# Taking the value products' bank one unit sooner in VectorE's order

### What does this kernel compute?

```python
q = _l2norm(q)
k = _l2norm(k)
attn = jnp.einsum('bhnd,bhmd->bhnm', q, k) * temperature
attn = jax.nn.softmax(attn, axis=-1)
out = jnp.einsum('bhnm,bhmd->bhnd', attn, v)
out = out.transpose(0, 2, 1, 3).reshape(B, N, C)
out = out @ proj_w.T + proj_b
...
t = t + _L0_ffn_ref(_ln_t(t), ...)
```

### What was edited?

The copy of a finished bank stands in VectorE's program at the beginning of unit 3 of the next phase, where it stood at the beginning of unit 4. The same constant places all four copies of an image, that of its last phase (in the next image's program) too. What the copy waits for (the count of value products `s_pv`), what it writes and what it releases (`s_o`) are the same, and so are the programs of the other engines.

```diff
 PV_UNITS = [GH * p + at for p in range(UNITS // GH) for at in ((6, 7) if p % (PHASE // GH) == 0 else (5, 7))]
-TAKE_AT = 4
+TAKE_AT = 3
 BANKS = 3
```

### What did one profiled run look like?

One profiled execution on the slowest core, in us unless ns is written; L12 is line 12 of the kernel. 1 busy time (PEld: TensorE's weight loads), 2 busy tenths in 40 slices (PEclk: granted clock), 3 DMA queues, 4 the chain that ended last, 5 costly groups with the idle time before them and its releaser, 6 DMA issues. The chain is left out here.

```text
span 2689.5 us, 58849 instructions
## 1 busy us (share of the span) xinstructions
PE 2451.9 (91%) x18693; PEld 1304.9 (49%) x18693; DVE 1673.7 (62%) x4869; ACT 1768.1 (66%) x2228; POOL 1419.0 (53%) x1137
## 2 busy tenths in 40 slices
PE   4799999999999999999999974999999999999975
PEld 2334334333433333343343222777777777777754
DVE  5657767766776686687678555555555555555522
ACT  2587777778777777777777752555555555555542
POOL 2434534533543554454355323777777777777750
PEclk9799999999999999999999997999999999999988
DMA  4221112212211211221121344444444444444429
GB/s 98 56 60 38 53 44 59 55 45 58 54 45 50 60 49 43 57 56 52 49 57 51 112 139 157 158 153 174 166 154 162 168 165 157 158 178 157 153 84 334
DMA packets 160582, 276.56 MB, mean 103 GB/s; under 512 B 21828, under 2 KB 129844, under 8 KB 150884
## 3 DMA queue, kind: packets, MB, share of 16 engines
q1 hardware_dynamic: 141908, 245.43, 28.4%
q0 software_dynamic: 13392, 27.97, 2.8%
q10 hardware_dynamic: 5056, 0.42, 0.2%
HBM read 174.07 MB, written 49.69 MB: 83 GB/s over the span
## 5 line engine op out<-in xcount | busy, mean ns | idle before, releaser
L818 ACT ACTIVATE probs<-ps_s 128x1024 f32<-128x1024 f32 x1024 | 1007.9, 1024 | 251.9 <-PE ps_s L717 246.0
L1391 POOL TENSOR_TENSOR h_split<-h_f,h_split 128x512 f16<-128x512 f32 x444 | 551.8, 1243 | 237.7 <-ACT h_f L1368 230.4
L730 PE MATMUL ps_o<-probs,v_aug 128*32 128x512 f32 x4096 | 551.2, 611 | 22.8 <-DVE o_sb L844 21.9
L1364 ACT ACTIVATE h_split<-ps_h,packs 128x512 f16<-128x512 f32 x444 | 305.1, 687 | 391.8 <-PE ps_h L1318 386.0
L1318 PE MATMUL ps_h<-m_xn_t,packs 128*128 128x512 f16 x2220 | 553.7, 380 | 0.5 <-DVE m_xn_t L1453 0.5
L1084 POOL TENSOR_TENSOR inv_norm<-sumsq,minus_half 128x16 f32<-128x16 f32 x128 | 376.2, 2939 | 281.6 <-DVE sumsq L1027 281.1
L1332 PE MATMUL ps_y<-packs,h_split 128*128 128x192 f16 x5328 | 511.9, 245 | 0.6 <-POOL h_split L1391 0.6
L1332 PEld LDWEIGHTS ps_y<-packs,h_split 128*128 128x128 f16 x5328 | 453.1, 97 | 105.1 <-POOL h_split L1391 1.0
L717 PE MATMUL ps_s<-stacks_odd 98*128 98x512 f16 x1024 | 301.5, 386 | 26.8 <-ACT probs L818 13.4
L717 PE MATMUL ps_s<-even 98*128 98x512 f16 x1024 | 300.9, 384 | 13.1 <-ACT probs L818 11.2
L1368 ACT ACTIVATE h_f<-ps_h,packs 128x512 f32<-128x512 f32 x444 | 301.7, 679 | 0.0
(11 more groups left out here) (213 smaller groups left out, 2807.4 us busy)
## 6 DMA issues: line engine op xcount, KB each, us to landing
packs<-expert_pack SPq DMA_DIRECT2D x74, 1635.0 KB, 6.7
even<-heads SPq DMA_DIRECT2D x192, 96.0 KB, 2.3
stacks_odd<-heads SPq DMA_DIRECT2D x192, 96.0 KB, 2.3
tile_rows<-sorted_rows SPq DMA_DIRECT2D x37, 400.0 KB
tokens<-in_x_dram SPq DMA_DIRECT2D x17, 768.0 KB, 5.5
y_in<-y_tokens SPq DMA_DIRECT2D x16, 768.0 KB, 8.6
out_dram<-y_out SPq DMA_DIRECT2D x16, 768.0 KB, 6.7
even<-heads SPq DMA_DIRECT2D x128, 48.0 KB
```

The costliest lines, as they stand in the source:

```text
L730: mm = pe.matmul(ps_o[32 * j:32 * j + 32, :], v_aug[:, par, m, g * GH + j, :], probs[:, (GH * p + j) % PRING, i * HALF:(i + 1) * HALF], st ...
L818: act.activation(probs[:, u % PRING, :], ps_s[:, u % 2, :, :].rearrange("p f n -> p (f n)"), ACT.Exp).then_inc(s_probs, 1)
L1364: act.activation(h_split[:, n % HSPLIT, 0, :], ps_h[:, n % HBUF, :], ACT.Gelu, bias=bias1(par, slot, k), scale=1.0 / WSCALE)
L1391: pool.tensor_tensor(h_split[:, n % HSPLIT, 1, :], h_f32[:, n % HBUF, :], h_split[:, n % HSPLIT, 0, :], ALU.subtract).then_inc(s_h, 1)
```

### How long did it take before?

| | us |
|---|---|
| median of 3 runs | 2689.95 (2688.51 to 2692.71) |
| profiled execution, its own time | 2691.2 |
| its span in the trace | 2689.5 |
| PE (TensorE matmuls) busy | 2451.9 (91%) |
| ACT (ScalarE) busy | 1768.1 (66%) |
| DVE (VectorE) busy | 1673.7 (62%) |
| POOL (GpSimd) busy | 1419.0 (53%) |

### Did it help?

The edit hardly moved the run time (-0.41%).

The change takes 2680.26 us (median of 7 runs, 2673.58 to 2684.29) against 2689.36 us before (7 runs, 2688.25 to 2692.71): ratio 0.9959, 95% interval 0.9944 to 0.9973. Some 9 to 13 us are won where 6 were forecast.

What follows compares the result with a forecast made beforehand. The prediction took TensorE to bound the attention part. About 14 images x 0.65 us at the first boundary gave 9 us, cut by a third to 6 us won: 2684 us, 80% range 2677 to 2691.

Steps and rivals of the forecast that it cites:

- TensorE as the limit, and only its gaps to be won: Attention part: TensorE's matmuls are busy 1408.68 of 1505.00 us, VectorE 1049.30; little beyond TensorE's own gaps can be won.
- The first turn, 0.65 us an image, 9 us in all, less a third: First phase boundary: about 0.65 us won, not 1.33, in about 14 images, 9 us; a third off for job-bank waits, 6 us.
- The other three boundaries lose little before and win little.: Phase boundaries other than the first: little time is lost there before the change, so little is won; no size given.
- The loss at turns with nothing to win, the way to 2694 us: Copy delays job-bank evictions at 64 boundaries: 48 x 0.2 = 10 us lost, less 6 won; slower by over 0.2%: chance 0.09.

### Why the prediction held in the time and missed in the place

An image has four phases. At each turn from one to the next TensorE's value products (the softmax weights times v) must wait until VectorE has copied their bank, and a turn's step is the time from the last value products of a phase to the first of the next.

The main cause: with its copy one unit sooner, VectorE gives the bank back in time, and TensorE's steps shorten at three of the four turns: from 6.14 to 5.19 us at the first, of which 0.57 us come back behind it, from 4.34 to 4.23 us at the third and from 3.78 to 3.46 us at the fourth. At the second the step is 3.33 us before and after in nearly all images. In the traces two images without a fall of the clock went from 189.50 to 187.88 us. With the first turn's copy alone moved, the kernel took 2684.34 us (ratio 0.9979, 0.9967 to 0.999), with the second's and third's alone 2687.1 us (0.9982, 0.9973 to 0.9991), with the fourth's alone 2688.67 us (0.999, 0.9981 to 0.9999), with these three together 2680.54 us (0.9965, 0.9954 to 0.9977). At the same mean clock the parts are worth 3.2, 3.8 and 3.6 us, in sum 10.6, and all together 10 to 11.

- **TensorE as the limit, and only its gaps to be won.** Right for the direction: its waits for the copied bank fell from 21.9 to 0.8 us, and two images without a change of clock went from 189.50 to 187.88 us. But VectorE, called loaded only for some units and with time to spare on average, sets the time around the first turn: with 0.8 us an image of its routing work left out, the changed kernel took 2669.44 instead of 2680.26 us.
- **The first turn, 0.65 us an image, 9 us in all, less a third.** The gain of the step was undersized: it took 5.19 instead of 6.14 us, 0.95 us won. The forecast had TensorE's transposes, which wait for a bank that VectorE now clears behind the copy, start 0.7 us later; they started 0.45 us later, 3.42 instead of 2.97 us behind the last value products. The give-back was undersized too. Two units later TensorE waits 0.53 us for an eviction by VectorE which didn't come earlier, and what is left is 0.33 us an image. The forecast kept 6 / 14 = 0.43 us, close, as the two errors nearly cancel. That VectorE's lateness caps this turn was shown by placing its copy behind the two evictions of its unit, the other turns as before: TensorE's waits for the bank fell to 3.0 us and those evictions weren't delayed, yet the kernel took 2688.17 us against 2691.03 us, 2.9 us won in place of the 17 us of removed waits. And with 0.8 us an image of VectorE work left out ahead of this turn all of it came off the time: 10.8 us, against 0.8 us x 13 images = 10.4.
- **"The other three boundaries lose little before and win little."** This step failed. They give more than the first: 9.5 us by the medians, 7.3 us at the same clock, with 18.6 us of TensorE's bank waits still in place. The prediction counted only idle time of the matmuls, and of that only 4.0 of the 21.9 us stood at these turns. Their weight loads waited for the copy too: 0.54 us at the third turn and 0.74 us at the fourth, where a weight load of value products stands 0.42 us even if it waits for nothing. Beyond that 0.42 us it is 0.12 and 0.32 us, and by 0.11 and 0.32 us the two steps shortened. At the second turn it is 0.42 us, nothing beyond, and nothing was won. At the fourth turn the copy stood behind two evictions that it now precedes in VectorE's order. These steps make 0.27 us an image (half of 2 x 0.11 + 0.32), or more where a loop has just turned (4.24 to 3.46 us in one case); with the three copies moved alone an image took 0.68 us less. Some 0.18 us of that lie at the first turn, whose copy had not moved; how the earlier copies bring that about stays open.
- **The loss at turns with nothing to win, the way to 2694 us.** It did not come: with only the later turns changed no loss shows.
- **The number.** 2684 us was forecast, 2677.81 to 2680.26 us measured, inside 2677 to 2691. It is right by a sum whose main term came from one turn of four, and the forecast of 6 us was low by the gain of the turns that it set to nothing. That the time still fell inside the range is in part luck: the first turn alone gave 3.2 to 5.7 us.
- **The clock.** It is no cause of the main gain, since that is there at equal clocks, but single runs go with it over some 10 us: the changed kernel took 2684.29 us at a mean clock of 0.970 and 2673.58 us at 0.975. The two profiled spans differ by 17.1 us and not by 9 in part for that: before has five stretches at half clock in the attention part, after none. On one chip the kernel before had a mean clock of 0.970 on average of 36 runs, the changed one 0.973 of 5. Whether the change itself makes such stretches rarer was not shown; if it does, part of the 13 us between 2691.03 and 2677.81 us comes that way.

The Trainium skill, page "PSUM — Partial Sum Buffer", section "Engine vs sequencer instructions", has it that VectorE's queue is strictly first in, first out, and that TensorE's matmuls start in program order while a weight load may overlap running matmuls. This trace agrees: the copy, ready to start at about 675.22 us (674.16 + 1.06), was begun at 679.56 behind other VectorE work, and weight loads show waits of 0.74 us where the matmuls behind them show 0.24 us.

### What carries over to other kernels?

When a bank's release stands in an in-order engine's program, look at every place where it recurs, and count the waits of weight loads as well as the idle time of matmuls, but only what goes beyond the idle time that they show where nothing is waited for (0.42 us here). The largest wait (1.33 us here) kept 0.33 us an image, while moving the copies at turns with waits of 0.1 to 0.3 us gave together twice that. A wait removed in front of an engine is kept only as far as the engine that supplies it later has room; where that is in doubt, follow the next job's supplier for some units, or take a little work off it and see. Compare small changes also between runs of the same mean clock, since one profiled pair can show double the gain, and read from the traces, image by image, where it lies.

### What was not expected of the hardware?

In a kernel whose matmuls are busy over 90% of the time, short stretches at half clock come and go between executions of the same program: where a loop turned and TensorE had stood for 2.2 to 2.7 us, the granted clock then was 0.50 in one trace and stayed 1.00 in the other. Two images with such a stretch took 190.2 to 192.8 us before, without one 189.50 us. The seven runs of the change spread over 10.7 us, those of before beside them over 4.5 us, a later series of 15 over 10.3 us. The Trainium skill, page "TensorE: Matmul & The Clock Gate", section "What's actually happening", says that TensorE's clock is gated by how busy it has been of late and that the point at which it changes varies from run to run. Here it fell behind such a standstill in one trace and not in the other, which agrees. Why the kernel with the first copy behind the evictions ran all of its four times at 0.975 or 0.976 stays open.
